# A perceiver layer on one core: another order around two roots and a mask sum, and a last product accumulated in two banks

## What was changed

Five pieces are moved or replaced. VectorE converts context tile 22 ahead of batch 0's inverse root instead of among the normalisations. ScalarE sums mask tile 2 behind batch 1's root and normalisation instead of ahead of them. ScalarE takes the high part of weight tile 2 ahead of the sum of mask tile 3, and that of tile 3 ahead of mask tile 4. In the second column half of down, product m4 writes its two column halves of 256 into two banks, each with its own signal; in that half every matmul of 512 columns of m4 becomes two of 256. At the end VectorE scales and adds the first column half, then waits for the second and does the same.

```diff
--- before.py
+++ after.py
@@ -204,6 +204,7 @@
         m7_done = sem("m7_done")
         m3_done = sem("m3_done")
         m4_done = sem("m4_done")
+        m4_half = sem("m4_half")
         c11_part = sem("c11_part")
         m5_part = sem("m5_part")
         c12_part = sem("c12_part")
@@ -247,6 +248,10 @@
 
         def down_bank(u, pos):
             return bank[(7 * u + pos) % 8]
+
+        def m4_bank(m):
+
+            return down_bank(1, 6) if m == 0 else down_bank(0, 6)
 
         def done(n):
 
@@ -639,6 +644,26 @@
                                                 stop=j == STEPS - 1 and t == 3 and h == 1, skip_group_check=True)
                 last.then_inc(signal, 1)
 
+            def down4_in_halves(d):
+
+                u, j = DOWN[d]
+                g, t0 = j // 2, 4 * (j % 2)
+                if j == 0:
+                    pe.wait_ge(down_step, 7)
+                for m in range(2):
+                    for t in range(4):
+                        for h in range(2):
+                            lo = t * BANK + m * BANK // 2
+                            last = nc.tensor.matmul(m4_bank(m)[:, m * BANK // 2:(m + 1) * BANK // 2],
+                                                    hid[g][:, A22, t0 + t, h, :],
+                                                    down_block(d, B21)[:, lo:lo + BANK // 2],
+                                                    start=j == 0 and t == 0 and h == 0,
+                                                    stop=j == STEPS - 1 and t == 3 and h == 1, skip_group_check=True)
+                    if j == STEPS - 1:
+                        last.then_inc(m4_half, 1)
+                if j < STEPS - 1:
+                    last.then_inc(m4_done, 1)
+
             def down1(d):
                 if d == 0:
                     pe.wait_ge(c21_ready, 2 * QUADS - 2)
@@ -680,7 +705,10 @@
                 pe.wait_ge(t4_ready, QUADS + d + 1)
                 if d == 0:
                     pe.wait_ge(c21_ready, 2 * QUADS)
-                down_product(d, 6, A22, B21, m4_done)
+                if d < STEPS:
+                    down_product(d, 6, A22, B21, m4_done)
+                else:
+                    down4_in_halves(d)
 
             for d in range(len(DOWN) - 2):
                 for part in (down1, down2, down5, down6, down7, down3, down4):
@@ -756,12 +784,12 @@
             context(*range(28, CTX_TILES))
             mask_sum(0, 0, 0)
             mask_sum(1, 0, 1)
-            mask_sum(2, 0, 2)
             root(3, 1)
             act.wait_ge(shift_ready, 1)
             for j in range(NB // 2, NB):
                 nc.scalar.activation(L[:, 1, j * BANK:(j + 1) * BANK], X[:, 1, j * BANK:(j + 1) * BANK],
                                      ACT.Identity, bias=shift, scale=rstd[1]).then_inc(act_norm_ready, 1)
+            mask_sum(2, 0, 2)
             fp32_copies(12, 1)
 
 
@@ -780,9 +808,10 @@
 
             act.wait_ge(fp32_ready, 8)
             x_high(SPLIT.start, 8)
-            for k in range(2, 4):
-                mask_sum(k + 1, (k + 1) // 4, (k + 1) % 4)
-                weights_high(k, k % 4, True)
+            weights_high(2, 2, True)
+            mask_sum(3, 0, 3)
+            weights_high(3, 3, True)
+            mask_sum(4, 1, 0)
             x_high(8, SPLIT.stop)
             with act.Fori(1, KT // 4 - 1) as i:
                 for m in range(4):
@@ -1074,13 +1103,13 @@
             vec.tensor_reduce(umax, us[:, :], AXX, ALU.max, apply_absolute_value=True).then_inc(max_ready, 1)
             context(*range(14, 19))
             residual(1, 0, s12, ALU.mult, (conv_used, KT),
-                     between={1: lambda: context(19), 3: lambda: context(20), NB: lambda: context(21)})
+                     between={1: lambda: context(19), 3: lambda: context(20), NB: lambda: context(21, 22)})
             inverse_root(2, 0, 1.0)
             for j in range(NB):
                 normalised(0, slice(j * BANK, (j + 1) * BANK)).then_inc(norm_ready, 1)
                 if j % 2:
-                    context(22 + j // 2)
-            context(24, 25, 26)
+                    context(23 + j // 2)
+            context(25, 26)
             dve.wait_ge(max_all, 1)
             then(vec.tensor_scalar(fscale, gall, uall, float(D) ** 2, ALU.mult, ALU.mult))
             then(vec.tensor_scalar(fscale, fscale, 1e-30, 1e30, ALU.max, ALU.min))
@@ -1483,13 +1512,11 @@
             scale_out(c12_out[:, :], high1, BANK, 13)
             add_out(8, 0, c12_out[:, :], high1, BANK)
             dve.wait_ge(u3_added, 1)
-            dve.wait_ge(m4_done, done(QUADS + len(DOWN) - 1))
             for m in range(2):
                 part = slice(m * BANK // 2, (m + 1) * BANK // 2)
-                vec.tensor_tensor(c21_out[:, part], down_bank(1, 6)[:, part],
+                dve.wait_ge(m4_half, m + 1)
+                vec.tensor_tensor(c21_out[:, part], m4_bank(m)[:, part],
                                   down_scale[:, low1 + part.start:low1 + part.stop], ALU.mult).then_inc(c_scaled, 1)
-            for m in range(2):
-                part = slice(m * BANK // 2, (m + 1) * BANK // 2)
                 add_out(9 + m, 1, c21_out[:, part], low1 + part.start, BANK // 2)
 
 
```

## What the kernel has to compute

```python
def reference(x, ctx, s1, z1, s2, z2, weight, mask, gate_t, up_t, down_t, gate_s, up_s, down_s):
    # 1: quantised product with a context matrix of 2048 x 2048 per batch
    x = x + fake_quant(layernorm(x), s1, z1) @ fake_quant(ctx, s2, z2)
    # 2: product with a weight whose 32 x 32 blocks are on where the mask's block sum is over 0
    on = mask.reshape(64, 32, 64, 32).sum((1, 3)) > 0
    x = x + layernorm(x) @ (weight * repeat(on, 32)).T
    # 3: gated feed-forward layer with ternary weights, 7168 hidden features
    h = layernorm(x)
    hidden = silu(h @ (gate_t * gate_s[:, None]).T) * (h @ (up_t * up_s[:, None]).T)
    return x + hidden @ (down_t * down_s[:, None]).T
```

## Baseline

| what | before |
|---|---|
| time, median of 3 runs | 721.71 us |
| the profiled execution: its own time, its span | 722.12 us, 720.3 us |
| TensorE (PE) busy | 682.2 us, 95% of the span |
| VectorE (DVE) busy | 554.5 us, 77% |
| ScalarE (ACT) busy | 292.6 us, 41% |
| GpSimd (POOL) busy | 114.6 us, 16% |
| PE, line 636 on hid_a (down, 128 x 512 f16) | 224 matmuls, 48.9 us busy |
| PE, line 448 (stage 1) | 59.8 us busy, idle before 14.7 us |
| chain that ended last | PE 71%, DVE 11%, DMA 8%, ACT 5%, issue 4% |

### Profiler output for the unedited kernel

One profiled execution on the slowest core, in us unless ns is written; L12 is line 12 of the kernel. 1 busy time (PEld: TensorE's weight loads), 2 busy tenths in 40 slices (PEclk: granted clock), 3 DMA queues, 4 the chain that ended last, 5 costly groups with the idle time before them and its releaser, 6 DMA issues.

```text
span 720.3 us, 11432 instructions
## 1 busy us (share of the span) xinstructions
PE 682.2 (95%) x4642; PEld 490.7 (68%) x4642; DVE 554.5 (77%) x647; ACT 292.6 (41%) x401; POOL 114.6 (16%) x177
## 2 busy tenths in 40 slices
PE   2787889999999999999999999999999999999997
PEld 1342446888688888888888888888885444444443
DVE  5897789999899877677677767776789898594337
ACT  5998868877444333323232323233355132100000
POOL 0010000003103313211321232122010111121100
PEclk9999999999999999999999999999999999999999
DMA  8999997999939999999999999998873989999981
GB/s 366 418 419 421 420 422 298 421 420 331 211 57 182 211 211 201 165 173 197 153 168 174 197 158 162 173 196 144 153 150 48 174 167 182 215 176 235 172 151 58
DMA packets 49962, 161.21 MB, mean 224 GB/s; under 512 B 4216, under 2 KB 4472, under 8 KB 41464
## 3 DMA queue, kind: packets, MB, share of 16 engines
q0 software_dynamic: 38528, 88.09, 67.7%
q1 hardware_dynamic: 11376, 72.41, 24.5%
q10 hardware_dynamic: 8, 0.00, 0.0%
HBM read 246.47 MB, written 2.10 MB: 345 GB/s over the span
## 4 chain that ended last, share of the span: by engine, by line
PE 71%; DVE 11%; DMA 8%; ACT 5%; issue 4%; DVEq 0%; POOL 0%; ACTq 0%; SPq 0%; POOLq 0%
PE bank L555 39%; PE bank L636 19%; PE bank L499 9%; DMA raw<-in_ctx 2%; DMA raw<-in_mask_t 2%; ACT q L717 2%; PE bank L502 2%; DMA ring_odd<-in_up 2%; DMA ring<-in_down 1%; DVE conv L1015 1%; PE bank L448 1%; DVE hid_a L1275 1%; DVE stats L940 1%; PE bank L441 1%; DMA X<-in_x 1%
## 5 line engine op out<-in xcount | busy, mean ns | idle before, releaser
L555 PE MATMUL bank<-xc,ring 128*128 128x256 f16 x2016 | 222.7, 273 | 0.1
L555 PEld LDWEIGHTS bank<-xc,ring 128*128 128x128 f16 x2016 | 197.1, 98 | 23.7 <-issue 0.9
L555 PE MATMUL bank<-xc,ring_odd 128*128 128x256 f16 x1024 | 113.9, 273 | 0.8 <-ACT quad L874 0.8
L555 PEld LDWEIGHTS bank<-xc,ring_odd 128*128 128x128 f16 x1024 | 100.2, 98 | 12.6 <-issue 1.1
L448 PE MATMUL bank<-conv,xt 128*128 128x512 f16 x256 | 59.8, 387 | 14.7 <-DVE conv L1015 13.0
L717 ACT ACTIVATE q<-raw,small 128x2048 uint8<-128x2048 f32 x32 | 65.6, 2091 | 4.7 <-DMA raw<-in_ctx 4.6
L448 PEld LDWEIGHTS bank<-conv,xt 128*128 128x128 f16 (+1 forms) x256 | 25.0, 99 | 48.5 <-issue 19.0
L405 POOL DMA_DIRECT2D ring<-in_down x56 | 30.6, 548 | 163.2 <-PE bank L636 141.8
L366 POOL DMA_DIRECT2D ring<-in_gate x28 | 20.4, 727 | 224.6 <-ACT raw L751 112.6
L636 PE MATMUL bank<-ring,hid_c 128*128 128x512 f16 x224 | 49.7, 379 | 0.0
L636 PE MATMUL bank<-ring,hid_a 128*128 128x512 f16 x224 | 48.9, 379 | 0.5 <-DVE ring L1347 0.5
(11 more groups left out here) (140 smaller groups left out, 943.6 us busy)
## 6 DMA issues: line engine op xcount, KB each, us to landing
raw<-in_ctx SPq DMA_DIRECT2D x32, 1024.0 KB, 17.5
ring<-in_down POOLq DMA_DIRECT2D x56, 512.0 KB, 7.9
raw<-in_mask_t SPq DMA_DIRECT2D x16, 1024.0 KB, 14.4
raw<-in_w_t SPq DMA_DIRECT2D x15, 1024.0 KB, 12.5
ring<-in_gate POOLq DMA_DIRECT2D x28, 512.0 KB, 11.0
ring<-in_up POOLq DMA_DIRECT2D x28, 512.0 KB, 13.4
ring_odd<-in_gate POOLq DMA_DIRECT2D x26, 512.0 KB, 10.9
ring_odd<-in_up POOLq DMA_DIRECT2D x26, 512.0 KB, 12.9
```

Of the source, the lines that this page charges most:

```text
L555: last = nc.tensor.matmul(to[:, g * 2 * P:(g + 1) * 2 * P], w_block(n, x, p)[:, g, k, :], xc[:, c, k, :, :].rearrange("p h r -> p (h r)"), ...
```

## Expected

The prediction took TensorE to bound the kernel from batch 1's transposes at 105.56 us on. Its terms, 1.05 + 0.3 + 0.55 - 0.15, took about 1.75 us off, giving 720.0 us, between 719.2 and 721.1 us.

## Measured

Change in run time: -0.2%.

The changed kernel takes 720.97 us (median of 22 runs, 720.07 to 721.93) beside 722.2 us for the kernel before, run beside it (22 runs, 720.62 to 726.17). The ratio is 0.998, with a 95% interval of 0.9972 to 0.9987: about 1.2 us faster, and the interval leaves out 1. The profiled execution took 721.5 us, with a span of 719.7 us.

A forecast was written before the change was run, and what follows sets the result against it.

The forecast's parts named there:

- the pieces around the roots: Around both batches' roots: batch 1's root freed from mask tile 2, 1.05 us off, and tile 22 converted earlier, 0.3 us.
- The root freed from mask tile 2: Batch 1's root: no longer behind ScalarE's wait for and sum of mask tile 2, so about 1.05 us comes off.
- Tile 22: Stage 1: converting it before batch 0's root closes most of a 3.09 us stall; about 0.3 us reaches batch 1's variance.
- No new wait: Stage 2: transposes' copies stand behind the mask sum, but a TensorE row of about 3.5 us between prevents a wait.
- 0 for taking the high parts of weight tiles 2 and 3 ahead of masks 3 and 4: ScalarE's order around stage 2: weights ahead of these masks make up for the later copies, given 0.
- way to the slow side: Early stage 2: late mask sums delay weight tiles 3 and 4, TensorE stalls some 3 us, about 723 us; slower: 0.06.
- The last additions: Kernel end: one multiplication and one addition run under the second column half, first store leaves earlier; about 0.55 us off.
- Twice as many matmuls in the last product: Down's last product: 56 matmuls become 112 of 256 columns, costing 0.15 us in all.
- Should therefore reach the end: Batch 1's transposes to the end: feed-forward has next to no idle time, so an earlier TensorE start reaches the end.

## Afterwards

### Why the predicted time held and not all of its steps

The main cause of the measured gain is the sum of mask tile 2, which moved behind batch 1's root: this move alone took the kernel to 0.9987 of its time (0.9979 to 0.9996), about 0.9 us, while converting context tile 22 earlier, alone, gave 1.0002 (0.9992 to 1.0012). All of the change gave 0.998 (0.9972 to 0.9987), from 722.2 to 720.97 us. The forecast was 720.0 us, 1.75 us below the 721.71 us known before the change; the median moved by 1.23 us, to near the slow edge of the forecast range. The term that came out too large is that of the pieces around the roots: 1.05 and 0.3 us were put down for them, and alone they measured 0.67 us (721.94 to 721.27; ratio 0.998 to 0.9997).

- **The root freed from mask tile 2, 1.05 us: right, and incomplete.** Counted from the landing of mask tile 1 (a load whose place no piece of the change moves), the root came 1.28 us earlier (7.06 to 5.78 us), which is the 1.05 and the share of tile 22 together. What the forecast left out is TensorE's clock. In the profile before, TensorE waited 2.75 us for the transposes, the granted clock behind that wait was 0.58, and the 16 transposes took 3.24 us; after, it waited 1.75 us, the clock was 1.00, and they took 1.99 us. With that, the first products of split weights came 2.56 us earlier after the landing (22.11 to 19.55): the transposes' earlier start gives 1.26 of it, and the remaining 1.30 comes behind that start, where the clock differs. The Trainium skill, page "TensorE: Matmul & The Clock Gate", section "Why this matters for your kernels", advises against long idle gaps between bursts of matmuls, as the clock falls back behind them. This trace agrees that the clock falls (0.58), but its gap of 2.75 us is a little shorter than those that the page warns of, and here the measurement decides.
- **Tile 22, 0.3 us: right in size, but it gave nothing by itself.** The variance came 0.26 us sooner after the landing (6.01 to 5.75 us), and 0.27 us sooner with tile 22 alone moved (5.74); there the root still stood behind the mask sum, and the kernel gained nothing. That it counts once the mask sum has moved too is read from the traces.
- **"No new wait" behind the later copies, and 0 for taking the high parts of weight tiles 2 and 3 ahead of masks 3 and 4: wrong, and this step failed.** TensorE waited 1.10 us for weight tile 4. ScalarE summed mask tile 4 ahead of x's second high part, so VectorE stood still for 2.44 us before x's low part, and weight tile 4 comes behind that. With those two calls in the other order the wait went, stage 2 ended 1.42 us earlier, and the kernel took 0.9967 of its time (0.9956 to 0.9979). With the mask sum alone moved, and the high parts in their old order, the wait was 0.37 us and stage 2 ended 92.59 us after the landing, beside 93.02, so that order seems to have cost about 0.4 us. The forecast named late weight tiles as its way to the slow side, with 3 us, and gave them no share of the likeliest case.
- **The last additions, 0.55 us: right in the trace, unresolved in the timing.** From the end of the last product to the end of the last addition it was 1.53 us and is 1.00. Alone, the piece measured 1.0 (0.999 to 1.001), which holds 0.5 us and nothing at all.
- **Twice as many matmuls in the last product, 0.15 us: right.** A pass of 16 matmuls of 256 columns takes 1.75 us (640.42 to 642.17), one of 8 of 512 takes 1.73; seven passes make about 0.16 us.
- **"Should therefore reach the end": right, with a leak that the forecast did not see.** In the profiled execution TensorE's wait for the first difference that VectorE makes for down's last step grew from 0.3 to 1.2 us and took most of the 0.99 us that stage 2 had gained. It is a matter of single executions: in five of the six experiments' profiles the difference started from 693.01 to 693.89 us and no wait stood there, and in the sixth, where it started at 696.05, TensorE was itself late enough not to wait. Advancing stage 2 by a further 1.42 us, with x's second high part taken earlier, did not bring the wait back.

So two things that were left out of the sum, the clock (in favour) and weight tile 4 (against), came near to cancelling. That the measured time lay in the forecast range is in part luck.

How often the old order loses to the clock can be counted from the mean granted clock of the single runs. Of 53 runs of the kernel before, 38 had 0.993 to 0.996 (the profile before, with its two falls, has 0.995) and 15 had 0.999 or 1.00; in the first set their medians were 722.25 and 721.31 us (20 and 10 runs), in the second 722.34 and 721.40 us (18 and 5), 0.94 us apart each time. All 50 runs of the kernels with both the tile and the mask moved had 0.999 or 1.00. The kernel with only the pieces around the roots changed took 721.27 us, beside 721.31 us for the old order at the full clock in the same comparison. By this count the changed kernel gains around its roots mainly by keeping the clock, and the wait for weight tile 4 takes back about all of the direct lead of 1.3 us. The runs sort themselves into these groups; none sets the clock, so this is a comparison and not an experiment.

What stays open is when the clock falls and for how long. In the profile of the kernel with only the last additions changed, which has the old order around the roots, the half clock behind the 3.09 us wait of stage 1 lasted longer (24 products took 8.18 us instead of 7.04). The variance was then later than the mask sum, TensorE waited only 1.75 us, and stage 2 ended 93.06 us after the landing, as with the change; in the profile before it was 94.17. That run's mean clock was 0.995 like the others', so the mean does not tell the two ways apart.

### What to carry to other kernels

In this kernel each engine's list is served in order, so a cheap call that waits for a late load must not stand ahead of one that the critical engine needs; and after such a move one follows every later call of both engines to the next point where TensorE asks for something, as the displaced work comes due there. A wait on TensorE is to be priced with the slower clock that may follow it (here about 1.3 us behind a wait of 2.75 us). Two profiles are compared from a common event, not from the start of the span, and the granted clock of the single runs is worth counting where their times spread.

### What the runs showed of the hardware that was not expected

- The same wait of 3.09 us was followed by half clock for different lengths: 24 products took 7.04 us in one execution and 8.18 in another. The Trainium skill, page "TensorE: Matmul & The Clock Gate", section "What's actually happening", says of how many matmuls a kernel runs at the lower clock at its start that "it's run-variable"; the two durations agree, here in the middle of a kernel.
- A wait of 2.75 us was followed by a granted clock of 0.58 over the next 3.5 us. Behind one of 3.03 us, with tile 22 alone moved, the fall came later: 0.84 from 106 to 109 us and 0.59 from 109 to 112, so the transposes took 2.63 us and the products behind them the rest, and stage 2 ended as late as before (94.18 beside 94.17 us after the landing). Waits of 1.75 us were followed by no fall in six profiles.
- Neither wait brings the clock down every time: 15 of 53 runs of the kernel before kept a mean of 0.999 or 1.00, though the order of its calls is the same in all.
- The single times of the kernels with both the tile and the mask moved spread over 1.0 to 2.0 us (the changed kernel 1.9, 22 runs), those with at most one of the two moves over 2.9 to 3.6 us, and the kernel before, in three sets of 22 to 30 runs, over 2.4 to 5.6 us. The granted clock accounts for a part of this: the two groups of the kernel before lie 0.94 us apart.
